# Moving a final normalise, and its output product, to other places of a recurrent two-layer pass

### What is the reference?

```python
def reference(x, ...):
    x = x + _L0_attn_ref(_layernorm(x), ...)      # two layers, then lnf
    x = x + _L0_ffn_ref(_layernorm(x), weights, scale, bias)
    return x

# one layer of _L0_attn_ref
p = layer_norm(x, ln1_g[i], ln1_b[i]) @ proj_w[i] + proj_b[i]
q, k, v, xo = jnp.split(p, 4, axis=-1)            # 16 heads of 8
scores = jnp.einsum('bhld,bhmd->bhlm', q, k) * D[None]
ret = jnp.einsum('bhlm,bhmd->bhld', scores, v)
ret = (ret * jax.nn.silu(xo)) @ reto_w[i] + reto_b[i]
x = x + ret
h = layer_norm(x, ln2_g[i], ln2_b[i])
x = x + jax.nn.gelu(h @ ffn1_w[i] + ffn1_b[i], approximate=False) @ ffn2_w[i] + ffn2_b[i]

# _L0_ffn_ref
w = (weights >= 0.0).astype(x.dtype) * 2.0 - 1.0
y = jnp.clip(jnp.einsum('bsi,oi->bso', x, w) * scale + bias, -100, 100)
```

### What does the change do?

VectorE's last normalise moves from the end of its turn to a place ahead of the mask of tile 3 in the same turn. The transposes of its result and their copy (`tail`) stay in the turn after. The product, bias, clip and sum get an argument of their own, `done`, and run one turn later still, in turns 0 and 2: on TensorE the product stands behind the second norm's transposes, on VectorE the bias stands behind the state sum, and GpSimd's clip and sum follow it. The wait for the bias moves from the first to the second part of the feed-forward's first product, since only the second uses `F[1]`; the wait for the copy stands there too. In the last turn all stays in the turn of its transposes. The other edits only pass the argument.

```diff
--- before.py
+++ after.py
@@ -235,15 +235,17 @@
         def run(eng, play):
 
 
-            play(Turn(0, -1), True, False, None, None, None)
+            play(Turn(0, -1), True, False, None, None, None, None)
             for c in range(PHASES):
-                play(Turn(0, c), True, True, Turn(0, 2) if c == 3 else None, None, None)
+                play(Turn(0, c), True, True, Turn(0, 2) if c == 3 else None, None, None, None)
 
             def turns(i, count):
                 for c in range(PHASES):
                     play(Turn(i, c), c < count, True, *(
-                        (None, Turn(i, -2), None), (Turn(i, -1), None, Turn(i, -2)),
-                        (None, Turn(i, -1), None), (Turn(i, 2), None, Turn(i, -1)))[c])
+                        (None, Turn(i, -2), None, Turn(i - 1, -1) if i > 1 else None),
+                        (Turn(i, -1), None, Turn(i, -2), None),
+                        (None, Turn(i, -1), None, Turn(i, -2)),
+                        (Turn(i, 2), None, Turn(i, -1), None if c < count else Turn(i, -1)))[c])
 
             for i in range(1, STEPS - 1):
                 turns(i, PHASES)
@@ -402,8 +404,11 @@
                             pe.wait_ge(z1_lok, f.count(1, 2) if has_r else f.count(1, 1))
                             if has_r:
                                 pe.wait_ge(sum_out, f.count(1, 1))
+                        if n == 1:
+                            if done is not None:
+                                pe.wait_ge(yb_ok, done.group(1, 1))
                             if tail is not None:
-                                pe.wait_ge(yb_ok, tail.group(1, 1))
+                                pe.wait_ge(z4_tok, tail.group(1, 1))
                         if n >= 2:
                             pe.wait_ge(gelu_ok, f.count(HC, n - 1))
                         high_passes(F[n % 2][:, :], w1_h[:, fly, w[n]], w1_l[:, fly, w[n]], z2_h[:, :])
@@ -519,10 +524,10 @@
                     whole_sums()
                 if has_r:
                     by_token()
-                if tail is not None:
-                    last_product(tail)
                 if has_f:
                     z2_transposes()
+                if done is not None:
+                    last_product(done)
                 if has_r and not has_f:
                     other_biases()
                 if has_f:
@@ -1048,10 +1053,10 @@
                     second_normalise()
                 if has_r:
                     decayed_queries()
-                if tail is not None:
-                    last_bias(tail)
                 if has_r and has_f:
                     whole_sums()
+                if done is not None:
+                    last_bias(done)
                 if has_r:
                     keys(1)
                 if has_f:
@@ -1089,13 +1094,14 @@
                         first_norm(r.after(1))
                     mask_diagonal(2, 0)
                     mask_diagonal(2, 1)
+                if lst is not None:
+                    last_normalise(lst)
+                if has_r:
                     mask_whole(3)
                     apply_gates()
                     if not r.final:
                         dve.wait_ge(projected, r.count(OUTS, OUTS))
                         low_part(r.after(1), z1_l, F[1], z1_h, z1_hok, z1_lok)
-                if lst is not None:
-                    last_normalise(lst)
 
             first_norm(Turn(0, 0))
 
@@ -1189,12 +1195,12 @@
                                             ALU.add).then_inc(u3_ok, 1)
 
                 def output():
-                    pool.wait_ge(yb_ok, tail.group(1, 1))
+                    pool.wait_ge(yb_ok, done.group(1, 1))
                     carry_wait()
                     nc.gpsimd.tensor_scalar(YC[:, :, :], YB[:, :, :], CLIP, -CLIP, ALU.min, ALU.max).then_inc(yc_ok, 1)
-                    pool.wait_ge(yc_ok, tail.group(1, 1))
-                    pool.wait_ge(stored[tail.stream], tail.step(16, 16))
-                    nc.gpsimd.tensor_tensor(OUT[tail.stream][:, :, :], YC[:, :, :], U3[tail.stream][:, :, :],
+                    pool.wait_ge(yc_ok, done.group(1, 1))
+                    pool.wait_ge(stored[done.stream], done.step(16, 16))
+                    nc.gpsimd.tensor_tensor(OUT[done.stream][:, :, :], YC[:, :, :], U3[done.stream][:, :, :],
                                             ALU.add).then_inc(out_ok, 1)
 
                 if has_f:
@@ -1208,7 +1214,7 @@
                     pool.wait_ge(sum_out, f.count(1, 1))
                     nc.gpsimd.tensor_tensor(state[:, f.layer, f.stream, :, :], state_sum[:, :, :],
                                             over_tiles(con[:, C_SM:C_SM + CHUNK]), ALU.mult).then_inc(state_ok, 1)
-                if tail is not None and has_f:
+                if done is not None:
                     output()
                 if fin is not None:
                     inverse_root(rs3[:, :], vv3[:, :], ln3, fin.group(4, 4), rs3_ok)
```

More of the change, by code:

```diff
@@ L375, in ending, with play @@
                     mm.then_inc(signed, 1)
-            def play(s, has_r, has_f, fin, lst, tail):
+            def play(s, has_r, has_f, fin, lst, tail, done):
                 r, f = s.after(1), s
```

### What does the profiler show before the change?

The page is one execution under the profiler, slowest core; times in us unless marked ns, Lnnn a source line. Parts: engine busy times, 40 slices in busy tenths (PEclk is TensorE's granted clock), DMA queues, the critical chain, the costliest instruction groups (busy, mean ns, idle before and its releaser), DMA issues.

```text
span 782.2 us, 30931 instructions
## 1 busy us (share of the span) xinstructions
PE 724.7 (93%) x12992; PEld 610.7 (78%) x12992; DVE 607.8 (78%) x2167; ACT 485.0 (62%) x915; POOL 338.3 (43%) x390
## 2 busy tenths in 40 slices
PE   4899999999999999999999999999999999999984
PEld 3777878888787888877888787788887788877763
DVE  5667777787978878788787878878787877879766
ACT  2586656657766557766566665665676555676620
POOL 6432335354544536344452643535353453634432
PEclk9799999999999999999999999999999999999996
DMA  5010000010100101001010001001010010100000
GB/s 164 3 28 3 2 3 3 3 29 3 29 3 2 30 3 30 3 2 30 3 29 3 6 27 29 3 3 30 3 29 2 3 29 3 30 3 16 3 16 27
DMA packets 19481, 13.04 MB, mean 17 GB/s; under 512 B 784, under 2 KB 18576, under 8 KB 19344
## 3 DMA queue, kind: packets, MB, share of 16 engines
q1 hardware_dynamic: 17616, 9.49, 4.2%
q10 hardware_dynamic: 1728, 1.59, 0.6%
HBM read 6.88 MB, written 4.19 MB: 14 GB/s over the span
## 4 chain that ended last, share of the span: by engine, by line
PE 70%; DVE 20%; issue 5%; ACT 3%; DMA 1%; POOL 1%; POOLq 0%; DVEq 0%; ACTq 0%
PE R L453 15%; PE F L495 15%; PE RET L483 8%; PE F L320 4%; DVE Z L768 3%; PE F L312 3%; PE RET L469 3%; PE F L483 3%; PE F L316 3%; DVE gate L996 2%; PE R L320 2%; PE F L313 2%; PE R L312 2%; PE R L316 2%; PE R L313 2%
## 5 line engine op out<-in xcount | busy, mean ns | idle before, releaser
L1142 POOL TENSOR_TENSOR rs<-vv,power 128x4 f32<-128x4 f32 (+1 forms) x144 | 132.0, 923 | 374.5 <-DVE vv L774 345.6
L1009 DVE TENSOR_TENSOR S<-R,con 128x256 f32<-128x256 f32 (+1 forms) x224 | 126.0, 569 | 84.4 <-PE R L453 77.1
L453 PEld LDWEIGHTS R<-qd,kx 32*128 32x128 f32 x4096 | 128.3, 188 | 36.7 <-DVE S L1009 18.7
L453 PE MATMUL R<-qd,kx 32*128 32x128 f32 (+3 forms) x4096 | 141.8, 275 | 7.2 <-DVE S L1009 6.2
L666 ACT ACTIVATE S<-R 128x384 f32<-128x384 f32 x192 | 91.0, 488 | 50.0 <-PE R L453 40.2
L495 PE MATMUL F<-w,hid 128*128 128x128 f32 x992 | 119.0, 278 | 0.0
L495 PEld LDWEIGHTS F<-w,hid 128*128 128x128 f32 x992 | 113.1, 192 | 1.3
L690 ACT ACTIVATE hid<-F,f1bias 128x512 f32<-128x512 f32 x128 | 82.9, 685 | 24.2 <-PE F L316 24.1
L1138 POOL TENSOR_TENSOR X<-X,row 128x512 f32<-128x512 f32 x64 | 81.6, 1274 | 33.8 <-DVE Z L768 33.8
L612 ACT ACTIVATE v_in<-R,pbias 128x512 f32<-128x512 f32 x32 | 22.1, 689 | 106.9 <-PE R L316 106.9
L312 PE MATMUL F<-z_h,w_h 128*128 128x512 f32 x128 | 57.3, 447 | 27.3 <-DVE state_sum L1004 13.7
(11 more groups left out here) (120 smaller groups left out, 1384.8 us busy)
## 6 DMA issues: line engine op xcount, KB each, us to landing
xin<-x_dram SPq DMA_DIRECT2D x16, 256.0 KB, 3.3
out_dram<-OUT SPq DMA_DIRECT2D x15, 256.0 KB, 2.7
w<-ffn_w_dram ACTq DMA_DIRECT2D x2, 512.0 KB, 7.3
wp<-proj_w_dram ACTq DMA_DIRECT2D x1, 512.0 KB, 5.0
row<-rows_dram SPq DMA_DIRECT2D x1, 512.0 KB, 9.5
con<-consts_dram SPq DMA_DIRECT2D x1, 370.0 KB, 5.3
out_dram<-OUT SPq DMA_DIRECT2D x2, 128.0 KB, 1.8
wo_in<-reto_w_dram SPq DMA_DIRECT2D x1, 128.0 KB, 6.2
```

The lines of the kernel that those rows point to most:

```text
L453: mm = nc.tensor.matmul(window(R[g][:, 0:S_TILE], c), kx[quad(g), t * CHUNKS + c, :, :], queries, start=True, stop=True, skip_group_check= ...
L1009: nc.vector.tensor_tensor(S[t][:, banks, 0:n], RB[:, banks, 0:n], causal, ALU.mult).then_inc(masked, 1)
L1142: nc.gpsimd.tensor_tensor(dst, src, power[:, 0:dst.shape[1]], ALU.pow).then_inc(done, 1)
```

### What were the times without the change?

| what | value |
|---|---|
| time, median of three (lowest, highest) | 785.0 us (783.69, 785.58) |
| profiled execution, its own time | 784.08 us |
| profiled execution, span | 782.2 us |
| mean granted TensorE clock | 0.982 |
| busy: TensorE, VectorE, ScalarE, GpSimd | 724.7, 607.8, 485.0, 338.3 us |
| turn with `lst`, 401.47 to 423.82 us (from one mask of tile 3 to the next) | 22.35 us |
| turn with `tail`, 423.82 to 447.82 us | 24.00 us |
| first projection product to first feed-forward product, turn with `lst` (405.17 to 410.87) | 5.70 us |
| the same, turn with `tail` (427.53 to 434.79) | 7.26 us |
| the gate on VectorE, turn with `lst` and turn with `tail` | 0.68 and 1.76 us |
| output sum on GpSimd, in the turn with `tail` (436.05) | 1.33 us |

### Did it help?

The kernel now needs 0.84% less time.

The changed kernel takes 778.6 us (median of four, 777.23 to 778.97) against 785.3 us: ratio 0.9916, interval 0.9898 to 0.9933, so 6.7 us faster. The forecast of 786.5 us was on the other side, and its range (780 to 792) did not hold the time.

The account below looks back on a forecast made before the run. TensorE, busy 93% of the span, was taken as the bound. A loss of 1.55 us against a gain of 1.45 us gave +0.1 us a pair, times 14 pairs +1.5 us: 786.5 us, range 780 to 792.

Parts of the forecast that it names:

- The turn that is relieved: Turn with the last norm's transposes: about 1.15 us gained up to the first feed-forward product, 1.45 us with the gate.
- the gate's part: Gate stretched to 1.76 us beside GpSimd's output sum delays tile 0's mask by about 0.3 us; that delay goes.
- The normalise in its new slot: The 1.11 us normalise falls into VectorE's 1.49 us wait for the scores of tile 3, where it is free.
- The turn that takes the product: Turn between those with the last norm's transposes: loses 1.1 us, up to 1.8 us if a multiply stretches; estimate 1.55.
- collision: GpSimd's output sum (1.3 us) meets the last key multiply, needed by tile 0's scores; if stretched, loss up to 1.8 us.
- The other part: Bias waits for the product, ahead of keys and low part; low part ends about 413.0, 1.1 us later.
- this side: Last key multiply slips past the output sum unstretched: loss only 1.1 us, pair gains 0.35 us, time 780; faster 0.32.

### Why was the prediction wrong?

**Main cause.** The kernel became 6.7 us faster because the last norm's normalise (1.11 us on VectorE) left the head of the second norm's chain for a slot where VectorE waited 1.49 us for scores, and because the output product no longer stood ahead of that chain's transposes on TensorE. The first without the second gives part of the gain, and the second without the first gives none. A pair of turns took 46.26 us before and 45.75 us after, 0.51 us less. With the normalise moved alone it took 46.00 us (779.5 us for the kernel against 785.0; of these 5.5 us, 13 pairs explain 3.4; much of the rest lies in the last turn and stays open). With product, bias, clip and sum moved alone it took 46.67 us and the kernel got slower, 790.7 us. So the normalise is worth 0.26 us a pair with the product in its old place and 0.92 us with the product moved. That the product also went to another turn matters little: with the normalise moved and the product behind the second norm's transposes in its old turn, a pair took 45.85 us. The medians of the three faster kernels (779.5, 779.4, 778.6 us) are too close to rank them.

**The turn that is relieved (right).** I forecast that the turn with the last norm's transposes would gain 1.45 us: 1.15 us up to the first feed-forward product and 0.3 us from VectorE's gate, which GpSimd's output sum had stretched. It gained 1.55 us, 1.26 of them up to that product (7.26 to 6.00 us). With the output sum cut to a quarter in the kernel before, that turn gained 0.27 us, so the gate's part was well sized. The normalise in its new slot cost nothing, as forecast: moved alone it left the length of the turn that took it at 22.33 us.

**The turn that takes the product (wrong, the step that failed).** I charged it 1.55 us, between 1.1 us (the bias ahead of VectorE's low part, for which TensorE's low passes wait) and 1.8 us (GpSimd's output sum also falling on the last key multiply, for which the scores of tile 0 wait). So 0.45 us of it stood for a collision. It lost 1.04 us, because the collision did not take place: the multiply starts 0.19 us before the sum and runs its plain 0.48 us, and the sum stretches the gate behind it, at a cost of 0.1 us. When the clip was cut to almost nothing, so that the sum started 0.23 us before the multiply, the multiply took 1.33 us, a pair of turns 46.34 us and the kernel 785.2 us, against 785.3 before the change. That is the +0.1 us a pair that I had forecast. The cost was about right: the scores of tile 0 came 0.64 us later (8.98 instead of 8.34 us behind the first projection product), and I had priced that at 0.7 us. The order of the two instructions was wrong, and the forecast gave no start time for either. Between bias and sum GpSimd runs a one-column multiply of 0.36 us and the clip of 0.61 us; with the clip all but gone the order turned.

The other part was a little too high as well: the low passes came 0.86 us later, not 1.1. The bias ended about 0.1 us sooner than forecast, and the key multiply and the low part behind it took 0.99 instead of 1.1 us. This part holds only because that key multiply took 0.48 us; before, GpSimd's row add had stretched it to 0.86 us, and now it runs behind that add. My sum left room for the short one and did not say why.

**The sum.** Forecast 1.55 - 1.45 = +0.1 us a pair; measured 1.04 - 1.55 = -0.51 us a pair. Of the difference of 0.61 us, 0.51 lies in the turn that takes the product: 0.24 in the low part's delay, the rest in the collision. There were 13 such pairs and not 14: 6.6 us. The text had named this side, where the multiply slips past unstretched, with 1.1 us, 0.35 us a pair and 780 us, and gave it less weight. Its 1.1 us against 1.04 is close in part by luck: it left out the stretched gate and had the low part 0.24 us too late.

**A belief that the runs corrected.** Behind the forecast I took the product's turn to be the heart of the gain, and expected that with product and bias put back into the turn of their transposes, though behind the second norm's transposes, the kernel would need 783 to 788 us. It took 779.4 us. The product costs the turn that holds it about 1.1 us in either turn.

### What carries over to other kernels?

Two engines that meet at one point (here VectorE's normalised tiles and TensorE's queue ahead of their transposes) have to be relieved together: in one turn single moves gave 0.26 and 0.60 us, both gave 1.55 us. Small work at the head of a chain that nothing overlaps should first be offered to a wait later in the same engine's program. Where a forecast hangs on two instructions meeting on VectorE and GpSimd, write both start times with their error and price both orders: from a sum 0.19 us behind the multiply to one 0.23 us ahead of it is 0.4 us, and it was worth the whole 6.6 us here. A trace that shows such a meeting in one turn (here a key multiply at 0.81 beside the clip and one at 0.86 us beside a row add) gives the price for another.

### What did the runs show of the hardware?

In these traces GpSimd's instructions on 128x512 stretched what VectorE issued on SBUF operands while they ran. A key multiply of 0.48 us became 1.33 us when issued 0.23 us into a sum of 1.28 us, and ended 0.28 us behind it. It became 0.81 us beside the clip and 0.86 us beside a row add, and ended 0.28 us behind each. One that was issued 0.11 us before the end of the clip (410.29 us, changed kernel) kept its 0.48 us. The gate of 0.68 us became 1.77 us when issued 0.20 us into a sum of 1.41 us, and ended 0.56 us behind it. With the sum cut to one tile (0.60 us) the gate took 0.95 us. VectorE's bias, which reads PSUM, was issued 0.50 us into a row add of 1.27 us in the kernel before (433.65 us) and kept its 0.68 us. The Trainium skill ("SBUF — State Buffer", section "SBUF: two separate sides") says that VectorE in a mode with two ports, or with two SBUF inputs (these only against a GpSimd instruction that reads SBUF), and GpSimd take a shared pair of ports by an exclusive lock, and that whoever starts first holds it for its whole instruction. By that rule order decides, not overlap, and these rows agree: with 0.19 us of lead the multiply was untouched, with 0.23 us of lag it lost 0.85 us. No row shows the mode in which the multiply ran.

The other direction shows as well: GpSimd's one-column `held` multiply took 0.36 us when it was issued during a key multiply (409.46 us, changed kernel), and 0.19 us in the kernel before, where none ran beside it. The sum took 1.41 us when it started 0.19 us behind a key multiply and 1.28 us when it started first.

One kind of row does not fit the rule. GpSimd's powers for the second norm (128x2, two of them in 1.59 us from 407.11 us in the kernel before) ran while VectorE issued a key multiply at 408.18 us, and that one took its plain 0.49 us.
